# Four chained graph layers on eight cores: another arithmetic split in the GRU pipeline and a new instruction order on all four engines

## The chip, the cores and the metric

The kernel runs on all 8 cores of one Trainium2 chip. The metric is device time in microseconds of the slowest core. The engines are PE (TensorE), ACT (ScalarE), DVE (VectorE), POOL (GpSimd) and SP (SyncE, which here only issues DMAs). Each engine works through its own list in order; semaphores join the lists.

## The reference, cut to what matters

`x` is 64 graphs of 128 nodes by 128 features, `adj` 64 matrices of 128x128. Four layers follow each other, each with a residual, and each begins with `h = relu(layernorm(x))`. The change touches the first one. Over all 64 graphs runs a chain in which a 128x128 weight matrix is the state of a GRU:

```
score = x @ pool_p / |pool_p|;  vals, idx = top_k(score, 128)
x_hat = x[idx] * tanh(vals)[:, None]
r = sigmoid(x_hat W_ir' + W W_hr' + b);  z = sigmoid(...)
n = tanh(x_hat W_in' + b_in + r * (W W_hn' + b_hn))
W = (1 - z) * n + z * W
out = A @ (x @ W)
```

With 128 nodes and k = 128 the top-k is a full sort by score. Layer 1 goes through the nodes one after the other, each node a gated cell that reads its neighbours' states. Layers 2 and 3 are graph convolutions with small dense products.

## The kernel before, in words

Every core runs the whole 64-step GRU chain, as the state goes from graph to graph, and keeps the result of every eighth step (`own` steps, t = 7, 15, ..., 63). These eight graphs are its part of all later layers. Some cores need more sweeps in layer 1 than others (the data decide), so the cores end at different times.

The GRU part is a software pipeline. `pipeline(total, steps)` goes through rounds s = 0, 1, ...; in each round it goes through its list of (lag, step) pairs and emits `step(s - lag)`. So a lag says in which round a step of graph t stands, and the place in the list says where in the round. Each of the four engines has its own list of pairs; there is no other scheduler. Before the change the GRU cell has lag `GRU = 9`: graph t's cell runs in round t + 9, and graph t + 9 is loaded and normalised beside it. I call the cell of graph u "step u".

The work of a graph, in order: DVE `stats_a`, `aggregate_a` (mean and variance); POOL `rstd_a` for two graphs at a time (add, power); DVE `mean_rstd_a` for two graphs (-mean times rstd); ACT `relu_a` (h = relu(rstd x - mean rstd)); DVE `score_a`; ACT `tanh_score`; PE `spread` (turn the score column into rows); DVE `rank`, `picks` (a permutation matrix times tanh score); PE `pick_rows`; ACT `copy_xa`; PE `gru_in_r/z/n` (input products). The cell itself: PE `gru_kept` (W_hr times z W) and `gru_state` (W_hr times m) end the r sum; ACT `sig_r`; DVE `gate_n` (hn_s), `gate_n2` (pre_s); ACT `tanh_n`; DVE `new_m` (m_s = (1 - z) n), from which the next step's `gru_state` starts. Beside it: ACT `sig_z` with 1 - z as a second instruction (omz_s), POOL `gate_z` (zw_s = z W), DVE `new_w` (w_s), PE `gru_state_w` (n and z sums).

Rarer steps share the rounds. For each own graph: `turn_w`, `copy_wn`, `layer0`, `x1`, `stats_b`, `aggregate_b`, `rstd_b`, `mean_rstd_b`, `relu_b`, `turn_h`, `copy_ht`. The preparation of layer 1: `row_sums`, `scale_low` (low_s, normalised adjacency), the store of low_s to a scratch in DRAM and 32 DMAs of `links` back from it, on SP; POOL `mask_links`, which waits for all 32; DVE `link_flags`; `prep_chains`, `chain_copies` count how many sweeps layer 1 needs. `all_more` (on PE inside `first_lane`) then reads the four counts `more_i` into registers of each engine with `load_more`, a sequencer's instruction (TENSOR_LOAD) followed by two register operations for each count. `first_inputs` starts layer 1's gate inputs; `adj_eps` and `fold_weights` prepare layers 2 and 3.

## Time and profile before

| | |
|---|---|
| median of 3 runs | 295.4 us (294.38 to 295.94) |
| the profiled execution | 294.64 us |
| its span, core 6, the slowest of 8 (281.3 to 292.7) | 292.7 us |
| busy: PE / DVE / ACT / POOL | 267.3 / 219.0 / 211.3 / 95.1 us |
| the GRU cell's largest single group, POOL zw_s x64 | 29.3 us busy |

Times below are microseconds from the start of core 6's span, durations of groups in ns. `L608` is a line of the kernel before. A matmul of f32 operands stands as two instructions with two weight loads (PEld); PE and PEld overlap. The granted clock 1.00 is 2.4 GHz, 0.50 is 1.2 GHz. A "q" behind an engine's name is its sequencer, whose instructions don't count as busy. Rows with a bracket tell how long the engine was idle and what ended it.

### The profile page before, as it was taken

Reading aid. Unit: us, or ns where it says so; the run is one execution under the profiler, and the core shown is the slowest. Engines: PE = TensorE matmul, PEld = TensorE weight load, DVE = VectorE, ACT = ScalarE, POOL = GpSimd, SP = SyncE. Lnnn points to the kernel's source line nnn. Section 1 sums busy time; section 2 is a strip of 40 time slices with the busy share of each in tenths; the row PEclk is TensorE's granted clock in tenths of the full one; section 3 lists DMA queues with packets and bytes.
Section 4 is the critical chain, followed back from the end, with each engine's and each line's share of the span. In section 5 each row is a group of like instructions: output and inputs, shape, how many; then the busy total and the mean of one; then the engine's idle time right before and its main releaser. Section 6 shows DMA issues by size and latency. Waiting matters only on the chain. (4 is left out here: it accounts for less than half of the span.)

```text
span 292.7 us, 7928 instructions; the slowest of 8 cores (281.3 to 292.7 us)
## 1 busy us (share of the span) xinstructions
PE 267.3 (91%) x2079; PEld 251.1 (86%) x2079; DVE 219.0 (75%) x1061; ACT 211.3 (72%) x763; POOL 95.1 (32%) x209
## 2 busy tenths in 40 slices
PE   3599999999999999999999995899899898985994
PEld 3499998999899999999998994898899798975883
DVE  2589999999899999998999864255555555575595
ACT  2479997998899999999988883465364564441873
POOL 4246344436446553444253121000000000031681
PEclk9999999999999999999999998799999999997999
DMA  5589100310200000000000000000000000000003
GB/s 124 154 203 259 28 3 2 83 26 15 65 2 2 2 3 2 1 3 0 3 1 3 0 3 1 0 2 2 13 9 0 11 11 4 16 6 3 1 0 82
DMA packets 18910, 8.44 MB, mean 29 GB/s; under 512 B 4373, under 2 KB 18856, under 8 KB 18856
## 3 DMA queue, kind: packets, MB, share of 16 engines
q1 hardware_dynamic: 18836, 7.81, 10.9%
q8 instruction: 22, 0.36, 0.5%
q14 instruction: 32, 0.26, 0.3%
q10 hardware_dynamic: 20, 0.00, 0.0%
HBM read 6.37 MB, written 1.05 MB: 25 GB/s over the span
## 5 line engine op out<-in xcount | busy, mean ns | idle before, releaser
L1178 PE MATMUL bank<-xa_s,w_t 128*128 128x128 f32 x384 | 69.1, 287 | 0.6 <-DVE pre_s L898 0.3
L1178 PEld LDWEIGHTS bank<-xa_s,w_t 128*128 128x128 f32 x384 | 57.6, 200 | 2.3 <-DVE pre_s L898 1.0
L512 POOL TENSOR_TENSOR zw_s<-z_s,w_s 128x128 f32<-128x128 f32 x64 | 29.3, 459 | 67.7 <-ACT z_s L617 67.5
L1178 PE MATMUL bank<-w_s,w_t 128*128 128x128 f32 x258 | 43.7, 292 | 0.0
L1178 PEld LDWEIGHTS bank<-w_s,w_t 128*128 128x128 f32 x258 | 33.8, 191 | 1.4 <-DVE w_s L912 0.2
L741 ACT ACTIVATE r<-bank 128x128 f32<-128x128 f32 x40 | 11.1, 278 | 32.3 <-PE bank L1178 32.3
L631 ACT ACTIVATE h_a<-x_res,rs_a 128x128 f32<-128x128 f32 x64 | 30.8, 482 | 3.8 <-DVE rs_a L865 3.8
L892 DVE SCALAR_TENSOR_TENSOR hn_s<-bank,bcol,r_s 128x128 f32<-128x128 f32 x64 | 22.3, 348 | 10.8 <-ACT r_s L608 6.6
L540 POOL TENSOR_TENSOR x_res<-x_res,h_own 128x256 f32<-128x256 f32 x4 | 2.9, 752 | 75.0 <-DMA h_own<-h_rows 75.0
L1178 PE MATMUL bank<-m_s,w_t 128*128 128x128 f32 x126 | 26.9, 295 | 0.1
L473 POOL TENSOR_TENSOR rs_a<-rs_a,mhalf 128x2 f32<-128x2 f32 x32 | 25.8, 805 | 2.5
L1221 PE MATMUL bank<-pick,h_a 128*128 128x128 f32 x128 | 25.2, 280 | 0.0
L1178 PE MATMUL bank<-zw_s,w_t 128*128 128x128 f32 x126 | 25.0, 280 | 0.0
L617 ACT ACTIVATE z_s<-bank,z_bias 128x128 f32<-128x128 f32 x64 | 23.5, 367 | 0.9 <-PE bank L1178 0.5
L1182 PE MATMUL bank<-ident,gate_in 128*128 128x128 f32 x120 | 23.2, 277 | 0.7 <-ACT gate_in L698 0.7
L608 ACT ACTIVATE r_s<-bank 128x128 f32<-128x128 f32 x64 | 17.7, 277 | 7.5 <-PE bank L1178 6.3
L898 DVE SCALAR_TENSOR_TENSOR pre_s<-bank,bcol,hn_s 128x128 f32<-128x128 f32 x64 | 22.4, 350 | 1.0
L850 DVE BATCH_NORM_STATS2 st_a<-x_res 128x6 f32<-128x128 f32 x64 | 18.4, 289 | 6.2 <-DMA x_res<-in_x_dram 6.2
L1213 PE MATMUL bank<-ident,score 128*128 128x128 f32 x64 | 18.0, 281 | 5.3 <-DVE junk L871 5.3
L878 DVE SCALAR_TENSOR_TENSOR junk<-bank,score,below 128x128 f32<-128x128 f32 x64 | 22.1, 345 | 0.9 <-PE bank L1213 0.9
L639 ACT ACTIVATE th<-score,rpn 128x1 f32<-128x1 f32 x64 | 18.7, 292 | 4.5 <-DVE junk L871 4.0
L887 DVE TENSOR_SCALAR pick<-iota,cnt,th 128x128 f32<-128x128 f32 x64 | 21.8, 341 | 0.0
(210 smaller groups left out, 756.1 us busy)
## 6 DMA issues: line engine op xcount, KB each, us to landing
x_res<-in_x_dram SPq DMA_DIRECT2D x15, 256.0 KB, 5.7
adj_s<-in_adj_dram SPq DMA_DIRECT2D x4, 128.0 KB, 4.6
adjn_scr<-low_s SPq DMA_DIRECT2D x1, 512.0 KB, 4.0
out_dram<-o_s SPq DMA_DIRECT2D x4, 128.0 KB, 2.6
h_own<-h_rows SPq DMA_DIRECT2D x24, 16.0 KB, 1.8
x_res<-in_x_dram SPq DMA_DIRECT2D x2, 128.0 KB, 2.6
w<-in_L_gnn_W_dram SPq DMA_DIRECT2D x2, 128.0 KB, 2.2
w_nat<-in_L_gnn_W_ih_dram SPq DMA_DIRECT2D x1, 192.0 KB, 3.2
```

Source lines behind the costliest of these rows:

```text
L473: g_.tensor_tensor(rs_a[:, both, 1:2], rs_a[:, both, 0:1], mhalf[:, 0:2].rearrange("p (a b) -> p a b", b=1), ALU.pow).then_inc(rsA, 1)
L512: g_.tensor_tensor(zw_s[:, :], z_s[:, :], w_s[:, t % 2, :], ALU.mult).then_inc(zo_done, 1)
L617: a.activation(z_s[:, :], bZ[:, 0:P], ACT.Sigmoid, bias=z_bias[:, t:t + 1]).then_inc(z_done, 1)
L631: a.activation(h_a[:, u, :], x_res[:, t, :], ACT.Relu, bias=rs_a[:, u, 2:3], scale=rs_a[:, u, 1:2]).then_inc(hA, 1)
L639: a.activation(th[:, t % UN, :], score[:, t % UN, :], ACT.Tanh, scale=rpn[:, 0:1]).then_inc(th_done, 1)
L878: v.scalar_tensor_tensor(out=junk[:, 1, u, :], in0=bSB[:, 0:P], scalar=score[:, u, :], in1=below[:, :], op0=ALU.subtract, op1=ALU.is_gt, a ...
L887: v.tensor_scalar(pick[:, u, :], iota[:, :], cnt[:, u, :], th[:, u, :], ALU.is_equal, ALU.mult).then_inc(pick_done, 1)
L892: v.scalar_tensor_tensor(out=hn_s[:, :], in0=bN[:, P:2 * P], scalar=bcol[:, 5:6], in1=r_s[:, :], op0=ALU.add, op1=ALU.mult).then_inc(hn_do ...
L898: v.scalar_tensor_tensor(out=pre_s[:, :], in0=bN[:, 0:P], scalar=bcol[:, 2:3], in1=hn_s[:, :], op0=ALU.add, op1=ALU.add).then_inc(pre_done, 1)
L1178: return mm(out_, l, r, start=start, stop=True, skip_group_check=True)
L1182: return mm(out_, in_, ident[:, :], start=start, stop=True, is_transpose=True, skip_group_check=True)
L1221: ins = mm(bXA[:, 0:P], h_a[:, u, :], pick[:, u, :], start=True, stop=True)
```

## The change

- `mean_rstd_a` and the scale of `relu_a` go: relu(rstd (x - mean)) = rstd relu(x - mean). POOL makes -mean (`minus_mean_a`) for two graphs, ACT computes relu(x - mean). rstd enters at the score (DVE `score_rstd`, two graphs), and at the pick values (POOL `tanh_rstd`, two graphs). `tanh_score` now takes two graphs at once. For own graphs ACT also makes `hn_own`.
- m_s becomes (z - 1) n, in one DVE scalar_tensor_tensor; omz_s goes; W = z W - m; the r product takes negated weights `whr_neg`.
- The n sums alternate between two banks (`bN0`, `bN1`); `layer0` moves from its own bank to columns 384:512 of `bW`, so `turn_h(g)` waits for `x1` of graph g + 1.
- `GRU` is 8, six slots instead of four (`UN`), `scale_low` in four parts of two graphs instead of two of four, `link_flags` in one instruction instead of two, the first loads of x in pairs, eight more idle-time matmul instructions at the start.
- All four lists have new lags and a new order.

```diff
-UN = 4
+UN = 6
-        SUM_AT, TURN_AT, SPREAD_AT, SCALE_AT, CLEAR_AT, WEIGHTS_AT = 9, 10, 16, 20, 9, 22
-        LOW_AT, MASK_AT, CHAIN_AT, EPS_AT, COUNT_AT = 26, 31, 32, 62, 61
-        GRU = 9
+        SUM_AT, TURN_AT, SPREAD_AT, SCALE_AT, CLEAR_AT, WEIGHTS_AT = 9, 10, 16, 17, 9, 22
+        LOW_AT, MASK_AT, CHAIN_AT, EPS_AT, COUNT_AT = 25, 31, 32, 62, 61
+        GRU = 8
...
-            sp.wait_ge(s_low, 2)
+            sp.wait_ge(s_low, NP)
...
+            def minus_mean_a(t, p):
+                both = slice(t % UN - 1, t % UN + 1)
+                pool.wait_ge(mvA, t + 1)
+                need(pool, hA, t - UN + 1)
+                g_.tensor_tensor(rs_a[:, both, 2:3], mv_a[:, both, 0:1], minus1[:, 0:2].rearrange("p (a b) -> p a b", b=1),
+                                 ALU.mult).then_inc(nmA, 1)
+            def tanh_rstd(t, p):
+                both = slice(t % UN - 1, t % UN + 1)
+                pool.wait_ge(th_done, p + 1)
+                need(pool, pick_done, t - UN + 1)
+                g_.tensor_tensor(thr[:, both, :], th[:, both, :], rs_a[:, both, 1:2], ALU.mult).then_inc(thrA, 1)
...
-            pipeline(T, [(GRU, gate_z), (GRU + 5, own(rstd_b)),
-                         (1, second(rstd_a)), (3, pool_norm), (0, clear_links),
-                         (0, mask_links), (0, mask_low), (0, fold_constants)])
+            pipeline(T, [(GRU, gate_z), (4, second(tanh_rstd)), (4, clear_links), (4, pool_norm), (0, fold_constants),
+                             (0, second(minus_mean_a)), (2, mask_low), (0, mask_links), (1, second(rstd_a)), (GRU + 4, own(rstd_b))])
...
-                act.wait_ge(z_done, t + 1)
-                need(act, m_done, t)
-                a.activation(omz_s[:, :], z_s[:, :], ACT.Copy, scale=-1.0, bias=1.0).then_inc(omz_done, 1)
...
-            pipeline(ROUNDS, [(GRU, chain(sig_r)), (6, chain(tanh_score)), (GRU, chain(sig_z)), (GRU, chain(tanh_n)), (7, chain(copy_xa)), (4, chain(relu_a)),
-                             (1, chain_copies), (GRU + 1, own(copy_wn)), (GRU + 7, own(relu_b)), (0, first_lane), (GRU + LATE, but_last(copy_ht)), (GRU + 8, last(copy_ht)), (0, all_more),
-                             (6, copy_weights1), (0, copy_weights2), (0, prep_copies), (0, fold_weights)])
+            pipeline(ROUNDS, [(GRU, chain(sig_r)), (GRU, chain(sig_z)), (3, first_lane), (2, chain(relu_a)), (GRU, chain(tanh_n)),
+                             (6, chain(copy_xa)), (0, prep_copies), (2, own(scale_own)), (GRU + 12, own(relu_b)), (1, chain_copies),
+                             (0, copy_weights2), (GRU + 22, last(copy_ht)), (0, fold_weights), (GRU + 13, but_last(copy_ht)),
+                             (10, all_more), (GRU + 1, own(copy_wn)), (3, chain(second(tanh_score))), (3, copy_weights1)])
...
-                v.tensor_tensor(m_s[:, :], omz_s[:, :], n_s[:, :], ALU.mult).then_inc(m_done, 1)
+                v.scalar_tensor_tensor(out=m_s[:, :], in0=z_s[:, :], scalar=1.0, in1=n_s[:, :], op0=ALU.subtract,
+                                       op1=ALU.mult).then_inc(m_done, 1)
...
-            pipeline(ROUNDS, [(GRU, chain(gate_n)), (2, chain(second(mean_rstd_a))), (GRU + 6, own(mean_rstd_b)), (GRU, chain(gate_n2)), (6, chain(rank)), (0, chain(stats_a)),
-                             (GRU, chain(new_m)), (1, chain(aggregate_a)), (GRU, chain(new_w)),
-                             (6, chain(picks)), (5, chain(score_a)),
-                             (GRU + 2, own(x1)), (GRU + 3, own(stats_b)), (GRU + 4, own(aggregate_b)),
-                             (2, pool_square), (7, biases), (0, biases1), (0, r_biases), (0, row_sums), (0, adj_eps), (0, scale_low), (0, link_flags),
-                             (0, more_sweeps), (0, fold_weights), (0, all_more)])
+            pipeline(ROUNDS, [(2, r_biases), (GRU + 4, own(stats_b)), (GRU + 9, own(mean_rstd_b)), (8, adj_eps), (2, biases1),
+                             (3, chain(score_a)), (0, fold_weights), (GRU, chain(gate_n)), (3, chain(second(score_rstd))),
+                             (GRU + 4, own(aggregate_b)), (GRU, chain(gate_n2)), (0, chain(stats_a)), (5, chain(rank)),
+                             (1, all_more), (GRU, chain(new_m)), (0, chain(aggregate_a)), (GRU, chain(new_w)), (5, chain(picks)),
+                             (2, scale_low), (2, pool_square), (0, row_sums), (4, biases), (0, more_sweeps), (GRU + 2, own(x1)),
+                             (0, link_flags)])
...
+                pe.wait_ge(x1_done, min(g + 2, G))
                 pe.wait_ge(s_lowm, g + 1)
                 turn(bW[:, P:2 * P], h_b[:, g, :], ident[:, :])
...
-            pipeline(ROUNDS, [(GRU, chain(gru_state)), (GRU, chain(gru_state_w)), (GRU - 1, chain(gru_in_r)), (6, chain(spread)),
-                             (7, chain(pick_rows)), (1, prep_chains), (GRU - 1, chain(gru_in_z)), (GRU - 1, chain(gru_in_n)),
-                             (GRU + 1, own(turn_w)), (GRU + 2, own(layer0)), (GRU + LATE, but_last(turn_h)), (GRU + 8, last(turn_h)),
-                             (0, prep_turns), (0, count_chains), (0, fold_weights), (GRU - 1, chain(gru_kept)),
-                             (6, turn_weights1), (0, turn_weights2), (0, first_lane)])
+            pipeline(ROUNDS, [(GRU, chain(gru_state)), (5, chain(spread)), (GRU, chain(gru_state_w)), (GRU, chain(gru_state_z)),
+                             (GRU + 13, but_last(turn_h)), (3, turn_weights1), (1, prep_chains), (GRU + 2, own(layer0)),
+                             (GRU + 1, own(turn_w)), (0, fold_weights), (GRU - 1, chain(gru_in_n)), (6, chain(pick_rows)),
+                             (1, count_chains), (0, prep_turns), (GRU - 1, chain(gru_bias_r)), (GRU - 1, chain(gru_in_r)),
+                             (0, turn_weights2), (GRU - 1, chain(gru_in_z)), (GRU + 12, last(turn_h)), (8, first_lane),
+                             (GRU - 1, chain(gru_kept))])
```

## Rows read from the trace of the kernel before

**Rows 1.** Tile view of r_s: min/median/max ns, first and last start.
```profile
L608 ACT ACTIVATE r_s<-bank x64: 266/278/278, 16.7 to 176.4; 128x128 f32<-128x128 f32 x64
```
**Rows 2.** Windows: stretch, length, busy by engine, clock, DMA share, GB/s.
```profile
100.00:120.00 20.00, 20.00 (x171) 19.14 (x169) 18.48 (x99) 19.22 (x73) 8.49 (x19) 1.00 0.01 3
...
180.20:187.00 6.80, 6.03 (x29) 5.65 (x27) 2.26 (x10) 2.33 (x7) 0.75 (x2) 0.50 0.00 0
...
200.00:220.00 20.00, 18.65 (x160) 18.08 (x159) 11.19 (x44) 11.02 (x49) 0.00 (x0) 1.00 0.04 9
```
**Rows 3.** Timeline, a quiet step: start, length, engine, line, operation.
```profile
105.37 0.28 ACT L608 ACTIVATE r_s<-bank 128x128 f32<-128x128 f32 x1
...
106.88 0.27 DVE L905 TENSOR_TENSOR m_s<-omz_s,n_s 128x128 f32<-128x128 f32 x1
...
107.21 0.30 PEld L1178 LDWEIGHTS bank<-m_s,w_t 128*128 128x128 f32 x2
...
107.74 0.28 ACT L608 ACTIVATE r_s<-bank 128x128 f32<-128x128 f32 x1
```
**Rows 4.** Timeline of the step before it.
```profile
104.24 0.28 DVE L905 TENSOR_TENSOR m_s<-omz_s,n_s 128x128 f32<-128x128 f32 x1
...
104.84 0.30 PEld L1178 LDWEIGHTS bank<-m_s,w_t 128*128 128x128 f32 x2
```
**Rows 5.** Lines, 20 to 180 us: busy us, mean ns, idle before.
```profile
L620 ACT ACTIVATE omz_s<-z_s 128x128 f32<-128x128 f32 x63 | 19.5, 310 | 2.0
...
L905 DVE TENSOR_TENSOR m_s<-omz_s,n_s 128x128 f32<-128x128 f32 x63 | 17.7, 280 | 1.8 <-ACT n_s L625 1.1
L871 DVE SCALAR_TENSOR_TENSOR junk<-h_a,p_bc 128x128 f32<-128x128 f32 x59 | 17.1, 290 | 0.0
...
L958 DVE SCALAR_TENSOR_TENSOR ae_s<-ident,eps,at_s 128x256 f32<-128x256 f32 x4 | 1.9, 479 | 0.0
```
**Rows 6.** Timeline: a POOL power beside the two-input w_s.
```profile
170.64 0.60 POOL L480 TENSOR_TENSOR rs_b<-rs_b,mhalf 128x1 f32<-128x1 f32 x1
...
170.85 0.29 DVE L912 TENSOR_TENSOR w_s<-m_s,zw_s 128x128 f32<-128x128 f32 x1
```
**Rows 7.** Timeline: from the last scale_low to the first flags.
```profile
49.58 0.69 DVE L967 TENSOR_TENSOR low_s<-adj_s,dinv_bc 128x512 f32<-128x512 f32 x1
...
74.11 0.29 POOL L521 TENSOR_SCALAR_AFFINE_SELECT links<-links 128x128 f32<-128x128 f32 x1 [0.72 <-DMA links<-adjn_scr]
...
77.87 0.29 DVE L978 TENSOR_SCALAR link_flag<-links 128x128 bf16<-128x128 f32 x1 [0.68 <-POOL links L521]
```
**Rows 8.** Timeline of the start: weight turns, first copied product.
```profile
10.83 1.51 PEld L1189 LDWEIGHTS bank<-ident,w_nat 128*128 128x128 f32 x7
...
13.81 0.28 ACT L647 ACTIVATE xa_s<-bank 128x128 f32<-128x128 f32 x1
```
**Rows 9.** Timeline between the last w_s and layer 1's first r.
```profile
178.42 0.29 DVE L912 TENSOR_TENSOR w_s<-m_s,zw_s 128x128 f32<-128x128 f32 x1 [0.26 <-DVE m_s L905]
...
180.42 0.23 PEld L1182 LDWEIGHTS bank<-ident,bias 128*128 128x128 f32 x1
180.59 0.29 DVE L916 TENSOR_TENSOR x_res<-x_res,bank 128x128 f32<-128x128 f32 x1 [1.87 <-PE bank L1275]
...
181.27 1.06 PE L1178 MATMUL bank<-xc,w_t 128*128 128x128 f32 x4
...
182.56 0.49 ACT L683 ACTIVATE h_b<-x_res,rs_b 128x128 f32<-128x128 f32 x1 [0.37 <-DVE rs_b L928]
...
182.96 0.60 ACT L698 ACTIVATE gate_in<-bank,bias 128x128 f32<-128x128 f32 x2
...
185.11 0.28 ACT L741 ACTIVATE r<-bank 128x128 f32<-128x128 f32 x1 [0.68 <-PE bank L1178]
```
**Rows 10.** Source view of L356, the register loads of load_more.
```profile
L356 PEldq TENSOR_LOAD <-more_i x4: 295/306/492, 176.2 to 178.3; - x4
...
L356 ACTq TENSOR_LOAD <-more_i x4: 274/280/471, 179.4 to 181.3; - x4
```

More of the change, by code:

```diff
@@ L144, in graph_layers @@
         hn_s, pre_s, zw_s = sb("hn_s", [P, P]), sb("pre_s", [P, P]), sb("zw_s", [P, P])
-        omz_s, m_s = sb("omz_s", [P, P]), sb("m_s", [P, P])
+        m_s = sb("m_s", [P, P])
         wn_s = sb("wn_s", [P, 2, P])
@@ L173, in graph_layers @@
         s_pload, s_hload, s_brload = sem("pool_vector_loaded"), sem("hold_loaded"), sem("r_bias_loaded")
-        s_xload = [sem(f"x_loaded{i}") for i in range(T // CHUNK + 1)]
+        s_xload = [sem(f"x_loaded{i}") for i in range(T // CHUNK + 2)]
         s_wt_ps, s_wt_sb = sem("w_turned"), sem("w_turned_copied")
@@ L613, in sig_z @@
                 need(act, zo_done, t)
-                need(act, omz_done, t)
+                need(act, m_done, t)
                 if t == 0:
@@ L630, in relu_a, with scale_own, tanh_score @@
                 u = t % UN
[L631 to L639 removed]
+                a.activation(h_a[:, u, :], x_res[:, t, :], ACT.Relu, bias=rs_a[:, u, 2:3]).then_inc(hA, 1)
+            def scale_own(t, g):
+                act.wait_ge(rsA, t // 2 + 1)
+                act.wait_ge(hA, t + 1)
+                need(act, xa_ps, t - STRIDE + 1)
+                a.activation(hn_own[:, :], h_a[:, t % UN, :], ACT.Copy, scale=rs_a[:, t % UN, 1:2]).then_inc(hO, 1)
+            def tanh_score(t, p):
+                both = slice(t % UN - 1, t % UN + 1)
+                act.wait_ge(sc_done, t // 2 + 1)
+                need(act, thrA, (t - UN + 1) // 2)
+                if t == 1:
+                    act.wait_ge(s_const, 12)
+                a.activation(th[:, both, :], score[:, both, :], ACT.Tanh, scale=rpn[:, 0:1]).then_inc(th_done, 1)
             def copy_xa(t):
                 act.wait_ge(xa_ps, t + 1)
[L644 removed]
+                need(act, xa_used, t - XN + 1)
                 need(act, out_ps, own_last(t - XN + 1))
@@ L871, in score_a, with score_rstd @@
                 v.scalar_tensor_tensor(out=junk[:, 0, u, :], in0=h_a[:, u, :], scalar=1.0, in1=p_bc[:, :], op0=ALU.mult,
-                                       op1=ALU.mult, accum_out=score[:, u, :]).then_inc(sc_done, 1)
+                                       op1=ALU.mult, accum_out=raw[:, u, :]).then_inc(sc_raw, 1)
+            def score_rstd(t, p):
+                both = slice(t % UN - 1, t % UN + 1)
+                dve.wait_ge(sc_raw, t + 1)
+                dve.wait_ge(rsA, p + 1)
+                need(dve, sp_ps, t - UN + 1)
+                need(dve, th_done, (t - UN + 1) // 2)
+                v.tensor_tensor(score[:, both, :], raw[:, both, :], rs_a[:, both, 1:2], ALU.mult).then_inc(sc_done, 1)
             def rank(t):
@@ L891, in gate_n @@
                 dve.wait_ge(r_done, t + 1)
-                v.scalar_tensor_tensor(out=hn_s[:, :], in0=bN[:, P:2 * P], scalar=bcol[:, 5:6], in1=r_s[:, :],
+                v.scalar_tensor_tensor(out=hn_s[:, :], in0=bN[t % 2][:, P:2 * P], scalar=bcol[:, 5:6], in1=r_s[:, :],
                                        op0=ALU.add, op1=ALU.mult).then_inc(hn_done, 1)
@@ L897, in gate_n2 @@
                 need(dve, n_done, t)
-                v.scalar_tensor_tensor(out=pre_s[:, :], in0=bN[:, 0:P], scalar=bcol[:, 2:3], in1=hn_s[:, :],
+                v.scalar_tensor_tensor(out=pre_s[:, :], in0=bN[t % 2][:, 0:P], scalar=bcol[:, 2:3], in1=hn_s[:, :],
                                        op0=ALU.add, op1=ALU.add).then_inc(pre_done, 1)
@@ L911, in new_w @@
                 need(dve, z_ps, t)
-                v.tensor_tensor(w_s[:, (t + 1) % 2, :], m_s[:, :], zw_s[:, :], ALU.add).then_inc(w_ready, 1)
+                v.tensor_tensor(w_s[:, (t + 1) % 2, :], zw_s[:, :], m_s[:, :], ALU.subtract).then_inc(w_ready, 1)
             def x1(t, g):
                 dve.wait_ge(out_ps, g + 1)
-                v.tensor_tensor(x_of(g), x_of(g), bO[:, 0:P], ALU.add).then_inc(x1_done, 1)
+                v.tensor_tensor(x_of(g), x_of(g), bW[:, 3 * P:4 * P], ALU.add).then_inc(x1_done, 1)
             def stats_b(t, g):
@@ L974, in link_flags @@
                 if hop == 0:
-                    for lane in both_lanes:
-                        dve.wait_ge(s_masked, LANES * m + lane + 1)
-                        need(dve, s_pow_ps, HOPS * m)
-                        v.tensor_scalar(link_flag[:, lane, :], link(lane, m, m), 0.0, None, ALU.not_equal).then_inc(s_flag, 1)
+                    dve.wait_ge(s_masked, LANES * (m + 1))
+                    need(dve, s_pow_ps, HOPS * m)
+                    v.tensor_scalar(link_flag[:, :, :], links[:, link_at[m]::link_at[NBK], :], 0.0, None, ALU.not_equal).then_inc(s_flag, 1)
             def more_sweeps(t):
@@ L1274, in layer0 @@
                 need(pe, x1_done, g)
-                mm(bO[:, 0:P], xa_s[:, t % XN, 1, :], wn_s[:, g % 2, :], start=True, stop=True).then_inc(out_ps, 1)
+                mm(bW[:, 3 * P:4 * P], xa_s[:, t % XN, 1, :], wn_s[:, g % 2, :], start=True, stop=True).then_inc(out_ps, 1)
             def turn_h(t, g):
```

115 lines of the change are left out of this document (62 added, 53 removed).

## The prediction

> **What bounds the kernel now.** I read the r gate's tile first. Its 64 instructions start between 16.7 and 176.4 us, so 63 GRU steps take 159.7 us, 2.535 each [rows 1]. That is over half the span and the only long stretch that the change touches. The windows say that PE, DVE and ACT are all nearly full there (20.00, 18.48 and 19.22 us of 20) [rows 2], so the page alone does not tell whether an engine or the loop through them is the limit. The timeline does. In a quiet step r_s goes from 105.37 to 107.74, 2.37 us, and nothing on its path waits: m_s ends at 107.15, the weight load for the next r product starts 0.06 later, r_s follows [rows 3]. In the step before, m_s ended at 104.52 and the load started at 104.84, because PE still had another graph's work ahead of it [rows 4]. So the loop's own latency is 2.37 us, and 159.7 - 63 x 2.37 = 10.4 us are collisions in the four in-order lists. That is all an order can win in the GRU stretch. No quiet step is shorter, so removed work off the path gives nothing by itself.
>
> After the last w_s (end 178.71) comes a serial passage to layer 1's first r at 185.11, 6.40 us [rows 9]. Everything behind it (layers 1 to 3, some 107 us) keeps its code.
>
> **The change part by part.**
>
> *The loop.* r_s, hn_s, pre_s, n_s stay on the path. m_s was a tensor_tensor of 280 ns; it becomes a scalar_tensor_tensor over two SBUF tiles, and the nearest row of that kind, the score, takes 290 [rows 5]: +0.01 x 63 = +0.6. Floor of the stretch: 63 x 2.38 = 149.9 us.
>
> *Taken off ACT.* omz_s (310 ns [rows 5]) and half of the score tanhs go. ACT is on the path only where it is late for r_s. Same answer for DVE: score_rstd takes mean_rstd's place, one for one. Negated weights, own-h scaling and the pair loads of x cost nothing inside the stretch, as ACT has more than 0.3 us a step to spare without omz_s. If that cover were gone they cost under 0.5 us in all.
>
> *The orders.* Against the quiet step I laid the new lists by hand. PE: state (m), then spread in the gap before w_s is ready, n, z, then the next graph's n product, which the second n bank frees from waiting for pre_s, pick_rows, r, z, kept. It fits in 2.38 except in rounds with turn_h (three more passes, about 0.1 us late, 7 times: 0.7). Before, such a round had 0.32 - 0.06 = 0.26 us [rows 3, 4]. DVE: hn, score_rstd, pre, stats, rank, m, aggregate, w, picks, score fits as before, with about 0.24 us of slack before the next hn_s. Row sums (4 rounds, 0.09 late each) and four quarter-size scale_low (about 0.1 each and one of 0.3) take 0.9 together; two scale_low of 0.69 us [rows 7] cost more before. fold_weights on PE and DVE, once: 0.6. For what I can't see I leave 1.3 (0 to 6; I take little, since each remaining wait I could place had slack).
>
> *A wait that grows.* mask_links for the first block waits for all 32 link DMAs. Before, the last scale_low started at 49.58 and ended at 50.27, and the mask could start at 74.11, 23.84 us later, on an idle POOL; the flags behind it then held DVE for 0.68 [rows 7]. Now scale_low ends in round 22 (step 14) instead of 21 (step 12), while the mask stays in round 31, now with step 23. From step 15's r_s, scale_low ends at +0.3; the mask starts at +24.1 and gate_z of step 24 behind it on POOL at +24.4. Without the wait gate_z would stand at 9 x 2.4 + 1.1 = +22.7. It holds zw_s back by 1.7, and zw_s is read by gru_kept, which PE has ahead of the next gru_state, with 0.15 of slack: +1.5 us (1.0 to 2.0, by the DMAs).
>
> GRU stretch: 149.9 + 0.7 + 0.9 + 0.6 + 1.5 + 1.3 = 154.9, against 159.7: **-4.8** (from -8 to -1).
>
> *The POOL pair.* minus_mean and tanh_rstd are two small additions per two graphs, in POOL's idle time. With six slots the power no longer waits for relu_a and moves beside w_s, whose end opens n and z. A power of 0.60 us began at 170.64 and a w_s in the middle of it still took 0.29 [rows 6]: cost 0. The Trainium skill (SBUF — State Buffer, "SBUF: two separate sides") says that a DVE instruction with two SBUF inputs and a GpSimd one that reads SBUF exclude each other on a shared port pair for the whole instruction. By that rule w_s would sit behind the power in every second step. This row of the trace disagrees; the rule's outcome stands below as a rival.
>
> *The start.* The first picks need weight turns and copies ahead of them now (copy_weights1 comes at lag 3, tanh_score of two graphs behind it on ACT, biases on DVE in round 4), while the weights are turned about 2 us earlier than the 10.83 of before, when spread(0) stood in front. I get the first xa_s at 14.2 instead of 13.81 [rows 8], and r_s(0) at 16.9: **+0.2** (-0.7 to +0.9).
>
> *The end of the stretch.* Three things move here.
> 1. turn_h of the seventh own graph now waits for x1 of the eighth (180.59 to 180.88 [rows 9]), and x1 stands behind the last adj_eps (479 ns [rows 5]) on DVE. Counted from the end of the last w_s: x1 +2.5 to +2.8, turn_h(6) +2.85.
> 2. PE's four register loads move from the wait for the last w_s (starts at 176.2 to 178.3 [rows 10]; with the last one's 0.3 and its register operations 2.7 us) to between turn_h(6) and first_inputs: +2.85 to +5.5. first_inputs then takes what it took, 180.42 to 182.33: +7.4.
> 3. ACT's four loads (starts at 179.4 to 181.3, in the same way 2.3 us [rows 10]) lay in the wait behind wn_s. Now all_more has lag 10 (round 82), behind the gate inputs (round 81) and ahead of relu_b of the last own graph (round 83). Gate inputs from +7.45, loads from +7.7 to +10.0, relu_b at +10.0. Before it stood at 182.56 - 178.71 = +3.85. From relu_b to r takes 2.55 as before [rows 9]. So r at +12.55 instead of +6.40: **+6.1**.
>
> What hid both sets of loads is gone, and nothing else is late enough to cover them. Bounds: +4.6, if the clock stays at 2.4 GHz there (7 passes and the last 2.55 us ran in a stretch granted 0.50, 1.2 GHz [rows 2], behind a PE that had waited for w_s; faster passes give back about 1.5); above, PE now idles longer, and another 6.8 us at 0.50 in layer 1, where it is busy 18.65 of 20 us [rows 2], could cost up to half of that: +6.1 + 3.4. I take 6.1.
>
> **Sum.** Against the profiled execution's own 294.64: +0.2 - 4.8 + 6.1 = +1.5, 296.1. The median of the runs shown is 0.8 above that execution, so 296.9.
>
> **The rivals.**
> - *The orders win and the end is cheap.* The GRU stretch loses nothing unseen and fold hides (153.0, -6.7), the clock stays up at the end (+4.6): -1.9, so 293.5. For it: 2.37-us steps are common already. Against it: the clock fell in this very gap before.
> - *The loads overlap.* The sequencers read their registers while waiting anyway, and only the x1 wait remains (+0.9 with adj_eps): 295.4 + 0.2 - 4.8 + 0.9 = 291.7. For it: PE's loads began at 176.2, before its last products were through. Against it: in program order they now stand behind a wait that ends at +2.85, and relu_b behind them.
> - *New waits in the loop.* The gaps I call enough are 0.05 to 0.2 us wide; if half the steps miss by 0.1, the stretch gives -1.8 only: 299.9. It decides from about 3 us of unseen waits on.
> - *The clock stays low longer* into layer 1: about +2.5 on the forecast, 299.4.
> - *The shared pair.* If w_s waited for the power's end, half a microsecond in 32 steps: +16, 312.9. Rows 6 speak against it.
> - *The change does not do what it says* (the steps stay at 2.53): -0.3 instead of -4.8, 301.4; the second n bank and the lighter ACT speak against that.
>
> **How the numbers follow.** Forecast 0.44 (own range 295.2 to 298.6), orders and cheap end 0.16, overlap 0.08, new waits 0.15, clock 0.12, shared pair 0.02, no effect 0.03. A measurement tells 0.5% (1.5 us) from no change, so "faster" is below 293.9: 0.08 + 0.12 of the 0.16 = 0.20. "Slower" is above 296.9: 0.15 + 0.12 + 0.05 + 0.16 of the forecast's = 0.48. Same: 0.32. Range: 292.6, below the cheap end but above the overlap case, to 300.2, which takes in new waits and the clock.
>
> **What would show it.** Right: 64 r_s over 154 to 156 us, most steps at 2.37 to 2.39; one step near r_s 24 longer by about 1.5, with POOL's mask released by the DMA; TENSOR_LOADs of PE between turn_h(6) and first_inputs, ACT's ahead of the last h_b, and 11 to 13 us from the last w_s to layer 1's first r. Wrong: that passage at 7 us; w_s longer than 0.3 beside a power; steps of 2.5 spread evenly. The forecast falls if the passage takes under 10 or the stretch over 158.

## The result and the profile after

The changed kernel takes 298.72 us (median of 8 runs, 296.57 to 300.13); the kernel before, run beside it, takes 294.82 (294.22 to 295.94). Ratio 1.0124, 95% interval 1.0085 to 1.0163: slower by 1.2%; the two medians lie 3.9 us apart. One of the eight runs (298.80) fell into a slower state of the chip, in which the cores of one die run longer at a lower granted clock; the ratio leaves it out. The profiled execution took 298.64 us.

All rows of after in this section come from its one profiled execution. Its cores and, from the page of its slowest core, core 3, TensorE's granted clock and the busy tenths of PE in 40 slices:

```profile
core 3: 296.6 us, clock 0.957
core 6: 292.0 us, clock 0.962
...
PE   6699999999799999999999963699899998996993
...
PEclk9999999999889999999999995579999999997998
```

Core 6 was the slowest before (292.7) and is 0.7 us faster in this execution. Core 3 went from 290.9 to 296.6 and sets its time. Over the eight runs the slowest core is core 6 four times (295.2 to 298.1), core 3 three times (296.3 to 296.8) and core 7 once. Only the profiled execution has a trace, so what core 6 loses in the others is not shown. The two cores have the same code, so comparing them here shows what the prediction missed. PEclk shows two places on core 3: slices 11 and 12 (about 80 us) and slices 25 to 27 (about 179 to 196 us).

**The GRU stretch.** Tile view of r_s (min/median/max ns, first and last start), core 6 and then core 3, to be read against [rows 1]:

```profile
L636 ACT ACTIVATE r_s<-bank x64: 277/278/279, 16.8 to 171.5; 128x128 f32<-128x128 f32 x64
...
L636 ACT ACTIVATE r_s<-bank x64: 277/278/280, 16.8 to 174.1; 128x128 f32<-128x128 f32 x64
```

Core 6 takes 154.6 us for its 63 steps and core 3 157.4. Before they took 159.7 and 160.3. A quiet step of core 6, from the timeline (compare [rows 3]):

```profile
112.71 0.28 ACT L636 ACTIVATE r_s<-bank 128x128 f32<-128x128 f32 x1 [0.19 <-PE bank L1216]
...
114.22 0.29 DVE L942 SCALAR_TENSOR_TENSOR m_s<-z_s,n_s 128x128 f32<-128x128 f32 x1
...
114.56 0.30 PEld L1216 LDWEIGHTS bank<-m_s,whr_neg 128*128 128x128 f32 x2
...
115.09 0.28 ACT L636 ACTIVATE r_s<-bank 128x128 f32<-128x128 f32 x1 [0.46 <-PE bank L1216]
```

The step takes 2.38 us. From the end of m_s (114.51) to the weight load is 0.05, as in the quiet step of before (0.06). Of the 63 steps of core 6, 39 now take 2.40 us or less, where 18 did before.

**The mask.** Timeline of core 3 (POOL, the next r) and behind it the windows of two stretches (length, busy by engine, clock, DMA share, GB/s); compare [rows 7]:

```profile
78.22 0.29 POOL L549 TENSOR_SCALAR_AFFINE_SELECT links<-links 128x128 f32<-128x128 f32 x1 [2.86 <-DMA links<-adjn_scr]
78.47 0.45 POOL L540 TENSOR_TENSOR zw_s<-z_s,w_s 128x128 f32<-128x128 f32 x1
...
78.98 0.49 PE L1216 MATMUL bank<-zw_s,w_t 128*128 128x128 f32 x2 [2.03 <-POOL zw_s L540]
...
79.73 0.28 ACT L636 ACTIVATE r_s<-bank 128x128 f32<-128x128 f32 x1 [2.43 <-PE bank L1216]
...
83.75 0.28 ACT L636 ACTIVATE r_s<-bank 128x128 f32<-128x128 f32 x1 [0.88 <-PE bank L1216]
...
76.00:80.00 4.00, 1.97 (x18) 1.78 (x17) 2.19 (x13) 1.57 (x7) 1.71 (x6) 0.99 0.41 94
80.00:83.40 3.40, 3.40 (x19) 3.34 (x18) 2.57 (x13) 1.70 (x7) 1.85 (x6) 0.50 0.20 38
```

zw_s waits behind the mask and the mask for its DMAs. On core 3 the step (from the r_s of graph 24 to that of graph 25) is 4.41 us, 2.03 over a quiet one. Then PE, which had stood for 2 us, is granted half its clock for 3.4 us, and the next step takes 4.02 (79.73 to 83.75). On core 6 the mask waited 2.04 us, the step took 3.61 and the clock stayed at 1.00. The wait differs from core to core, since the DMAs do: on cores 0, 2 and 3 that step is 4.88, 4.56 and 4.41 us and the clock fell behind it; on the other five it is 3.17 to 3.94 and the clock stayed. The next step takes 4.00 to 4.03 us on the three and 2.39 on the five: the clock costs 1.6.

**The end of the stretch.** Timeline of core 6 and its tile view of the register loads; compare [rows 9, 10]:

```profile
173.30 0.29 DVE L950 TENSOR_TENSOR w_s<-zw_s,m_s 128x128 f32<-128x128 f32 x1
...
175.87 0.28 DVE L954 TENSOR_TENSOR x_res<-x_res,bank 128x128 f32<-128x128 f32 x1
...
176.37 0.18 PEld L1332 LDWEIGHTS bank<-ident,h_b 128*128 128x128 f32 x1 [1.53 <-issue]
...
179.33 0.18 PEld L1220 LDWEIGHTS bank<-ident,bias 128*128 128x128 f32 x1 [2.35 <-issue]
...
181.12 0.62 ACT L730 ACTIVATE gate_in<-bank,bias 128x128 f32<-128x128 f32 x2 [3.42 <-PE bank L1216]
183.78 0.49 ACT L715 ACTIVATE h_b<-x_res,rs_b 128x128 f32<-128x128 f32 x1 [2.02 <-issue]
...
186.32 0.28 ACT L774 ACTIVATE r<-bank 128x128 f32<-128x128 f32 x1 [0.68 <-PE bank L1216]
...
L364 PEldq TENSOR_LOAD <-more_i x4: 297/307/496, 176.4 to 178.6; - x4
L364 ACTq TENSOR_LOAD <-more_i x4: 272/275/472, 181.1 to 183.0; - x4
```

The two holes are marked "issue" (2.35 and 2.02 us), and the loads fill them. From the end of w_s (173.59) to r is 12.73 us here and 12.73 to 12.77 on all eight cores; before it was 6.4 to 6.6 on six of them and 5.7 on the two (5 and 7) that kept their clock through it.

**Layer 1's first sweep.** ACT's timeline, the first three r of core 3, and the window of its stretch at half clock:

```profile
189.00 0.28 ACT L774 ACTIVATE r<-bank 128x128 f32<-128x128 f32 x1 [0.68 <-PE bank L1216]
193.18 0.28 ACT L774 ACTIVATE r<-bank 128x128 f32<-128x128 f32 x1 [1.42 <-PE bank L1216]
197.70 0.28 ACT L774 ACTIVATE r<-bank 128x128 f32<-128x128 f32 x1 [1.15 <-PE bank L1216]
...
179.00:196.00 17.00, 10.90 (x48) 10.07 (x49) 2.77 (x12) 4.79 (x16) 0.74 (x2) 0.50 0.01 1
```

Two r make a sweep: 8.71 us, where core 3 took 5.98 before. Core 6 took 6.43 (6.67 before). The clock is at 0.50 for 17.0 us on core 3 (6.8 before) and 13.7 on core 6. The balance of core 3 is: start +1.0, stretch -3.0, its last step -0.2, passage +6.2, layer 1 +2.0 (first sweep +2.7, the rest of it -0.7), finish -0.2, together +5.7 (rounded). That of core 6 is: start +0.1, stretch -5.0, last step -0.2, passage +6.3, first sweep -0.2, the rest of layer 1 -1.0, finish -0.7, together -0.7. So the code behind the first sweep, which the change leaves as it is, ran 1.7 us shorter on core 6. The rest of layer 1 is 0.2 to 1.0 us shorter on all eight cores; the runs do not say why.

### The profile page after: what moved, and what is told of

The parts are those of the page before. It is cut to its first block and busy times, and to the rows that moved or that the text cites. A ratio compares the mean times of both kernels' runs of the same rounds, so it can differ in the third digit from the quotient of the medians.

```text
span 296.6 us, 8104 instructions; the slowest of 8 cores (282.7 to 296.6 us)
## 1 busy us (share of the span) xinstructions
PE 268.7 (91%) x2087; PEld 254.7 (86%) x2087; DVE 218.0 (74%) x1059; ACT 180.0 (61%) x676; POOL 103.1 (35%) x274
## 3 DMA queue, kind: packets, MB, share of 16 engines
HBM read 6.37 MB, written 1.05 MB: 25 GB/s over the span
## 5 line engine op out<-in xcount | busy, mean ns | idle before, releaser
L1216 PE MATMUL bank<-xa_s,w_t 128*128 128x128 f32 x384 | 67.7, 284 | 0.1
L1216 PEld LDWEIGHTS bank<-xa_s,w_t 128*128 128x128 f32 x384 | 55.2, 197 | 0.4 <-ACT xa_s L679 0.4
L1216 PE MATMUL bank<-w_s,w_t 128*128 128x128 f32 x258 | 40.6, 280 | 0.0
L774 ACT ACTIVATE r<-bank 128x128 f32<-128x128 f32 x40 | 11.1, 278 | 32.1 <-PE bank L1216 32.1
L1216 PE MATMUL bank<-zw_s,w_t 128*128 128x128 f32 x126 | 27.8, 303 | 2.0 <-POOL zw_s L540 2.0
L1216 PE MATMUL bank<-m_s,whr_neg 128*128 128x128 f32 x126 | 28.8, 310 | 0.3 <-DVE m_s L942 0.2
L656 ACT ACTIVATE h_a<-x_res,rs_a 128x128 f32<-128x128 f32 x64 | 24.9, 391 | 3.4 <-POOL rs_a L482 3.4
L494 POOL TENSOR_TENSOR rs_a<-rs_a,mhalf 128x2 f32<-128x2 f32 x32 | 23.4, 732 | 2.5
L1216 PEld LDWEIGHTS bank<-zw_s,w_t 128*128 128x128 f32 x126 | 19.1, 191 | 4.4 <-POOL zw_s L540 3.8
L924 DVE TENSOR_SCALAR pick<-iota,cnt,thr 128x128 f32<-128x128 f32 x64 | 22.7, 355 | 0.0
L1216 PEld LDWEIGHTS bank<-m_s,whr_neg 128*128 128x128 f32 x126 | 19.0, 190 | 3.0 <-DVE m_s L942 0.7
```

The lines of the kernel that those rows point to most:

```text
L494: g_.tensor_tensor(rs_a[:, both, 1:2], rs_a[:, both, 0:1], mhalf[:, 0:2].rearrange("p (a b) -> p a b", b=1), ALU.pow).then_inc(rsA, 1)
L656: a.activation(h_a[:, u, :], x_res[:, t, :], ACT.Relu, bias=rs_a[:, u, 2:3]).then_inc(hA, 1)
L924: v.tensor_scalar(pick[:, u, :], iota[:, :], cnt[:, u, :], thr[:, u, :], ALU.is_equal, ALU.mult).then_inc(pick_done, 1)
L1216: return mm(out_, l, r, start=start, stop=True, skip_group_check=True)
```

## The experiments

Unless a text says otherwise, each is the kernel after with one thing changed. Ratios are to the kernel before, run beside them.

**1. The loads where there is room.** PE's four loads move to the end of round 71, and ACT's to just behind copy_wn, ahead of the seventh graph's relu_b.

```
-                             (10, all_more), (GRU + 1, own(copy_wn)), (3, chain(second(tanh_score))), (3, copy_weights1)])
+                             (GRU + 1, own(copy_wn)), (0, all_more), (3, chain(second(tanh_score))), (3, copy_weights1)])
...
+            def counts(t):
                 if t == T + GRU - 1:
                     load_more(pe, more, range(NBK))
...
-                             (GRU - 1, chain(gru_kept))])
+                             (GRU - 1, chain(gru_kept)), (0, counts)])
```

> The changed kernel with PE's and ACT's register loads put back into the wait for the last states (PE right behind the last cell, ACT behind copy_wn); nothing else. If the loads are what the passage to layer 1 pays for, the last w_s to layer 1's first r takes about 8 us instead of 12.75 (turn_h(6) at +2.6, first_inputs right behind, gate inputs at +5, relu_b at +5.4, r 2.5 later), the 17-us stretch of granted clock 0.50 is shorter, layer 1's first sweep takes 6.0 to 6.7 instead of 8.6, and the whole is 5 to 6.5 us faster than the changed kernel: ratio to the kernel before 0.992 to 0.997. If the wait for x1 of the next own graph or the new order of relu_b were the cost, it stays above 11 us and the time above 297.

Measured: 293.48 us, ratio 0.9957 (0.9928 to 0.9986). The time came out as expected, the passage did not: it takes 9.4 us, not 8. Over 3 us of it came back, so the place of the loads is what had cost them. The rest stayed, because ACT's loads now hold up relu_b of the seventh graph, which turn_h and first_inputs need; the rows stand under 4, whose passage is the same.

**2. ACT's loads alone.** Of the two edits only that of `all_more`; PE's loads stay.

> The changed kernel with only ACT's register loads put back behind copy_wn; PE's stay between turn_h(6) and first_inputs. By the sum each set has its own price: first_inputs still at +5.5, gate inputs at +7.5, relu_b at +7.9 instead of +10.2, r at +10.4. If the two sets overlapped, r would stay at +12.7.

Measured: 295.32 us in one run. Gate inputs at +8.0, last relu_b at +8.5, r at +11.1, each 0.5 to 0.7 later than expected. Moving ACT's loads saves 1.6 us of the passage and PE's a further 1.7. Each engine's set has its own price, and neither hides the other.

**3. The mask two rounds later.** MASK_AT 31 to 33, CHAIN_AT 32 to 34, COUNT_AT 61 to 63.

> The changed kernel with the masks, the flags and the chains they feed two rounds later (MASK_AT 33, CHAIN_AT 34, COUNT_AT 63). My reading: the 3.6-us step (4.4 and 4.0 on the cores whose clock falls right behind it) is POOL waiting for the 32 link DMAs; then all steps around 24 are under 2.75, no core shows a granted clock of 0.50 between 70 and 100 us, the GRU stretch is 153.0 to 153.8 us on every core instead of 154.4 to 157.9, and the time falls by 1.3 to 4 us, ratio 1.000 to 1.008. Rival: the clock falls by itself there, or the wait only moves: the stretch stays above 154.4 on the cores that lost it.

Measured: 295.57 us, ratio 1.0041 (1.0012 to 1.0070). The stretch is 153.9 to 154.7 us on all eight cores, somewhat above the 153.0 to 153.8 expected. The steps around 24 take at most 2.51 us, and no core loses its clock between 70 and 100 us. The passage is 12.75 as in after. Core 3's r_s and its mask, which waits for nothing now:

```profile
L636 ACT ACTIVATE r_s<-bank x64: 277/278/278, 16.8 to 170.8; 128x128 f32<-128x128 f32 x64
...
80.09 0.29 POOL L549 TENSOR_SCALAR_AFFINE_SELECT links<-links 128x128 f32<-128x128 f32 x1
```

On core 3 that is 3.4 us less, more than the 2.03 of its wait: the clock behind it had cost nearly as much.

**4. Both (1 and 3).**

> Both repairs together, loads hidden and masks later. If the two are independent the gains add: GRU stretch 153.4, passage 8, time 6.5 to 9 us under the changed kernel, 289.5 to 292, ratio 0.982 to 0.990. If hiding the loads shifts the bound elsewhere, the sum falls short by 2 us or more.

Measured: 292.68 us, ratio 0.9923 (0.9901 to 0.9945). The passage is still 9.4, and layer 1's first sweep is still 6.7 on four cores and 8.4 to 8.9 on the other four. That is less than expected, by the passage (8 expected). By the medians 1 and 3 gain 5.2 and 3.2 us over after and both together 6.0, 2.4 short of their sum. By the ratios they gain 1.7% and 0.8%, together 2.0%, and the 0.5% that is missing lies within the intervals. So it is not shown whether the two are independent. Core 6, timeline, ACT's loads behind copy_wn and what waits for them:

```profile
L364 ACTq TENSOR_LOAD <-more_i x4: 273/280/472, 173.8 to 175.6; - x4
...
176.16 0.49 ACT L715 ACTIVATE h_b<-x_res,rs_b 128x128 f32<-128x128 f32 x1 [2.11 <-issue]
...
176.71 0.18 PEld L1332 LDWEIGHTS bank<-ident,h_b 128*128 128x128 f32 x1 [2.30 <-ACT h_b L715]
```

**5. The kernel before with its loads late.** Before, with PE's loads directly ahead of first_inputs and ACT's directly ahead of the last relu_b.

```
-                if t == T + GRU:
+                if t == T + GRU + 5:
                     load_more(act, more, range(NBK))
...
                 if t == FIRST_LANE:
+                    load_more(pe, more, range(NBK))
                     first_inputs(0)
-                if t == T + GRU - 1:
-                    load_more(pe, more, range(NBK))
```

> The kernel before with nothing changed but the place of the register loads: PE's directly ahead of first_inputs, ACT's directly ahead of the last relu_b. If uncovered loads cost what stands behind them: PE's 2.7 us push first_inputs from +1.7 to +4.0 after the last w_s, ACT's run beside them, and the two overlap here because relu_b does not wait for the gate inputs; passage to layer 1's first r 8.1 us instead of 6.4, time +1.7 (ratio 1.003 to 1.010, a longer stretch at clock 0.50 included). If register loads were cheap for the engines, 6.4 and no change.

Measured: 296.59 us, ratio 1.0051 (1.0023 to 1.0080). Passage 7.8 instead of 6.4: 1.4 of after's 6.3. The tile view of core 6 shows why not more:

```profile
L356 PEldq TENSOR_LOAD <-more_i x4: 298/304/489, 179.5 to 181.8; - x4
L356 ACTq TENSOR_LOAD <-more_i x4: 272/276/476, 180.2 to 182.0; - x4
```

The two sets run side by side. In after relu_b, and ACT's loads with it, stand behind the gate inputs and so behind PE's loads, and the sets add up.

**6. The arithmetic alone.** Before, with only the cell rewritten: no omz_s, m_s = (z - 1) n, negated weights; lists and banks as they were.

```
-                act.wait_ge(z_done, t + 1)
-                need(act, m_done, t)
-                a.activation(omz_s[:, :], z_s[:, :], ACT.Copy, scale=-1.0, bias=1.0).then_inc(omz_done, 1)
...
-                v.tensor_tensor(m_s[:, :], omz_s[:, :], n_s[:, :], ALU.mult).then_inc(m_done, 1)
+                v.scalar_tensor_tensor(out=m_s[:, :], in0=z_s[:, :], scalar=1.0, in1=n_s[:, :], op0=ALU.subtract,
+                                       op1=ALU.mult).then_inc(m_done, 1)
```

> The kernel before with only the arithmetic of the cell changed (no 1 - z on ACT, m = (z - 1) n, negated r weights), its order kept. If the loop's latency of 2.37 us and the order are the limit, only steps in which ACT came late for r_s shrink: GRU stretch 158.3 to 160.0 us against 159.7, time within 0.5%. If ACT's load were the limit (0.2 us of issue time a step), the stretch falls by 10 us to about 150, ratio 0.965.

Measured: 294.67 us, ratio 0.9983 (0.9949 to 1.0016). The tile view and the window of core 6:

```profile
L610 ACT ACTIVATE r_s<-bank x64: 267/278/281, 16.5 to 176.4; 128x128 f32<-128x128 f32 x64
...
100.00:120.00 20.00, 20.00 (x170) 19.12 (x170) 18.44 (x100) 17.00 (x64) 8.54 (x18) 1.00 0.01 2
```

ACT's busy time falls from 19.22 to 17.00 us of 20 and the stretch does not move: 159.9. PE is still busy for all 20, in the same order. A lighter ACT list alone is worth nothing measurable in the old order.

**7. 1 - z back on ACT.**

> The changed kernel with 1 - z back on ACT behind sigmoid z and m from it, its order kept. Here relu_a stands between z and tanh n in a gap of 0.7 us that it fills; 1 - z (0.30 issue, after waiting for z) pushes n by about 0.35: steps of 2.7 us, GRU stretch about 177. If ACT has room, the stretch stays at 154 to 158. So the arithmetic would be worth little by itself and much as what the order stands on.

Measured: 309.17 us in one run. The median step is 2.66 and the stretch 167.9. The step is nearly the 2.7 expected; the 177 was a slip, as 63 x 2.7 is 170. ACT's timeline on core 6 shows why:

```profile
105.43 0.35 DVE L940 SCALAR_TENSOR_TENSOR pre_s<-bank,bcol,hn_s 128x128 f32<-128x128 f32 x1
105.62 0.31 ACT L650 ACTIVATE omz_s<-z_s 128x128 f32<-128x128 f32 x1
...
105.84 0.39 ACT L661 ACTIVATE h_a<-x_res,rs_a 128x128 f32<-128x128 f32 x1
...
106.13 0.29 ACT L655 ACTIVATE n_s<-pre_s 128x128 f32<-128x128 f32 x1
```

pre_s ends at 105.78 and n_s has to wait for h_a until 106.13. Put back into the new order as it stands, the removed operation costs 0.28 us in the median step. In the old one (6) removing it gains nothing.

**8. One n bank.** Both graphs' n product in the same bank, waiting for the last pre_s.

```
-        bN = (bN0, bN1)
+        bN = (bN0, bN0)
...
-                need(pe, pre_done, t - 1)
+                need(pe, pre_done, t)
```

> The changed kernel with one bank for the n sums (gru_in_n waits for pre_s of the step before, as in the kernel before), its order kept. PE reaches gru_in_n at about 0.93 us into a step and pre_s is read at 1.75, so all behind it (pick_rows, r, z, kept) and the next gru_state are 0.75 us later: steps of 3.1 us, GRU stretch about 195. If the second bank hardly matters, 154 to 158.

Measured: 332.69 us in one run. Most steps take 2.93 to 3.16, the stretch 190.4 to 192.4. PE's hole, core 6:

```profile
106.22 0.49 PE L1216 MATMUL bank<-xa_s,w_t 128*128 128x128 f32 x2 [0.55 <-DVE pre_s L935]
```

The hole of 0.55 is the added time: a step of 2.93 is 0.55 over 2.38. This order needs the second bank.

**9. The end laid out again.** 3, and then: PE loads one register in round 70 and three in round 71; ACT's loads behind relu_b of the seventh graph; the last relu_b ahead of the gate inputs; DVE one load a round from round 69; EPS_AT 62 to 60.

```
-                             (6, chain(copy_xa)), (0, prep_copies), (2, own(scale_own)), (GRU + 12, own(relu_b)), (1, chain_copies),
+                             (6, chain(copy_xa)), (0, prep_copies), (2, own(scale_own)), (GRU + 12, but_last(relu_b)), (GRU + 9, last(relu_b)), (1, chain_copies),
...
-                             (10, all_more), (GRU + 1, own(copy_wn)), (3, chain(second(tanh_score))), (3, copy_weights1)])
+                             (3, all_more), (GRU + 1, own(copy_wn)), (3, chain(second(tanh_score))), (3, copy_weights1)])
...
+            def counts(t):
+                if t == T + GRU - 2:
+                    load_more(pe, more, range(1))
                 if t == T + GRU - 1:
-                    load_more(pe, more, range(NBK))
+                    load_more(pe, more, range(1, NBK))
```

> The kernel after with the masks later (MASK_AT 33, CHAIN_AT 34, COUNT_AT 63) and the end of the stretch re-laid: one of PE's register loads moves to the end of round 70 and three to the end of round 71, ACT's four lie between relu_b(6) and the copies of h of the last own graph, relu_b(7) goes ahead of the gate inputs, DVE issues one load a round behind the picks, adj_eps comes two rounds earlier. Theory (the 6.3 us that the passage grew by are nothing but the lists' order): counted from the end of the last w_s, x1 +1.3, turn_h of the seventh own graph +1.6, first_inputs from +2.05, relu_b(7) +3.2, layer 1's first r at +6.1 with the clock at 0.50 and +5.2 with it at 1.00. That is 3.3 us under the +9.40 of the run with masks later and loads hidden (292.68 us, ratio 0.9923): about 289.3, ratio 0.978 to 0.985. The GRU stretch stays at 153.8 to 154.6, unless the earlier loads hold the last rounds' lists up, +0.3 to +1. Rival (the register loads cost their time wherever they are once the rounds take 2.38 us, so they only move into the stretch): stretch +2 to +2.7, ratio 0.988 to 0.993.

Measured: 287.42 us (6 runs, 286.68 to 288.17), ratio 0.9726 (0.9679 to 0.9774), faster than both kernels and better than expected. The kernel before took 295.56 beside this run and 294.6 to 294.8 beside experiments 1 to 8, 11 and 12; against those the ratio is 0.975. Core 6, timeline and register loads:

```profile
172.91 0.29 DVE L950 TENSOR_TENSOR w_s<-zw_s,m_s 128x128 f32<-128x128 f32 x1
...
176.43 0.49 ACT L715 ACTIVATE h_b<-x_res,rs_b 128x128 f32<-128x128 f32 x1
176.83 0.60 ACT L730 ACTIVATE gate_in<-bank,bias 128x128 f32<-128x128 f32 x2
...
178.98 0.28 ACT L774 ACTIVATE r<-bank 128x128 f32<-128x128 f32 x1 [0.68 <-PE bank L1215]
...
L364 PEldq TENSOR_LOAD <-more_i x4: 301/306/497, 169.7 to 172.1; - x4
L364 ACTq TENSOR_LOAD <-more_i x4: 272/274/474, 173.8 to 175.6; - x4
```

PE's loads now end before the last w_s. r comes at +5.8 us here, +5.7 to +6.6 over the cores, against 9.4 in 4. The passage gained what was expected. What came on top fits the clock: the stretch at 0.50 is 3.4 to 6.8 us long, where it was 10.2 to 13.7 in 4, and the first sweep of layer 1 takes 5.7 to 6.2 instead of 6.7 to 8.9. The GRU stretch pays 0.5 us for the earlier loads on every core: its last step takes 2.89 instead of 2.37. Several edits are bundled here, and no run divides the gain among them.

**10 to 12. Idle products that keep PE busy.** 9 with products that nothing reads (keep_busy): eight of them, three between PE's loads and five behind the last turn, layer 0 and first_inputs (10); three of these five, none between the loads (11); only the three between the loads (12). The expectations speak of nine, but the edit adds eight, and the trace of 10 has eight (16 matmul instructions between 170 and 177 us). The part between the loads, against 9:

```
-                    load_more(pe, more, range(1, NBK))
+                    for m in range(1, NBK):
+                        load_more(pe, more, range(m, m + 1))
+                        if m == 1:
+                            pe.wait_ge(s_rows, NP)
+                        keep_busy(1)
```

> The kernel a7_end_mended and beside it idle matrix products (keep_busy, nothing reads their result) on PE in its waits at the end of the GRU stretch: between its register loads, behind the last weight turn, behind layer 0's last products and behind first_inputs. Theory (the clock falls because PE waits, and the first sweep of layer 1 is long because it starts at 0.50): no stretch at 0.50 between 170 and 195 us or one shorter by half, layer 1's first sweep of r at 5.7 to 6.4 us where it is 6.7 to 8.7 without, and the time 1 to 3 us under a7_end_mended: ratio 0.970 to 0.979. Rival (the added products only stand in front of what the path waits for, and the clock falls all the same): passage +0.2 to +1 longer, same first sweep, 0 to 1 us over a7_end_mended.

> The kernel a7_end_mended (287.4 us, ratio 0.9726) with three of a8_end_kept_busy's nine idle products: one behind the last weight turn, one behind layer 0's last product, one behind first_inputs; none between the register loads. In a8_end_kept_busy the passage was 5.11 us on all cores, but PE then stood 0.8 to 1.4 us in front of layer 2 on cores 1, 3, 4 and 5, with no releaser that the trace shows. Theory A (those gaps come with the nine products and fewer of them do without): the gap is gone; and if these three hold the clock, passage 5.1 and first sweep 5.7, 0.5 to 1.2 us under a7_end_mended, ratio 0.969 to 0.972. Theory B (it is the wait in the register loads, before the last w_s, that brings the clock down): a stretch at 0.50 of 3.4 to 6.8 us begins at 173 to 176 us as in a7_end_mended, passage 5.8 to 6.6, ratio 0.971 to 0.975.

> The kernel a7_end_mended with only the idle products between the register loads at the end of round 71 (three), none in the waits behind the last w_s. Theory B (the wait in the loads brings the clock down): no stretch at 0.50 between 170 and 190 us on most cores, passage 5.1 to 5.3, first sweep 5.7, ratio 0.968 to 0.972. Theory A (the waits behind the last w_s, for wn_s, x1, xc and relu_b, bring it down): a stretch at 0.50 begins later, at 176 to 180 us, and lies in the first sweep of layer 1: passage 5.1 to 5.8, sweep 6.2 to 7.5, ratio 0.972 to 0.976. The gap of PE in front of layer 2, if it comes with the length of PE's code, is there in both runs or in neither.

Measured: 288.12 us, 0.9755 (0.9707 to 0.9803); 288.23, 0.9774 (0.9739 to 0.9809); 287.76, 0.9761 (0.9727 to 0.9795). None differs from 9 by more than the intervals, and none has the gain that the theories forecast. What they do to the clock is clear all the same. In one profiled execution each: with eight no core falls to 0.50 between 170 and 195 us, the passage is 5.1 and the first sweep 5.69 on all eight. With the three between the loads five cores are so (0, 1, 2, 3 and 6), and the other three fall at 175 to 176 us. With the three behind the loads all eight fall, between 173 and 176 us, as in 9. So on most cores it is the wait in the loads that brings the clock down, but not on all.

The 0.6 to 1.5 us that this saves in the passage did not reach the time. Core 4 of the run with eight, PE's timeline ahead of layer 2:

```profile
209.71 0.38 PE L1215 MATMUL bank<-links,zx 128*128 128x128 f32 x1 [0.20 <-DVEq L337]
211.14 0.49 PE L1215 MATMUL bank<-links,zx 128*128 128x128 f32 x3 [1.05 <-issue]
```

In the middle of four equal products PE stands for 1.05 us with no releaser. The same hole is 1.38, 0.83 and 1.11 on cores 1, 3 and 5 and absent on cores 0, 2, 6 and 7. With the three behind the loads (11) the same four have one of 0.5 to 0.8 near there, and cores 0 and 4 one of 0.6 at 197 us; with the three between them (12), cores 3, 4 and 5 have one of 0.3 to 0.8 and core 0 one of 0.2 at 196 us. In 9, and in after, no PE gap over 0.2 us of that kind stands in layer 1. Cores 1, 3, 4 and 5 are those whose second block of graphs needs no further sweeps, so that the code branches past them; cores 0 and 4 are those whose first block needs none. The Trainium skill (Runtime: NRT & Kernel Launch, "Instruction fetch mechanics") says that a taken branch to a page not yet fetched makes the engine wait for a fetch. That fits which cores have a hole and where. It was not isolated, and why a few products far ahead bring it out stays open.

## Why the prediction was right or wrong

*What held.* The forecast was 296.9, the range 292.6 to 300.2 holds 298.72, and "slower" had the largest chance. Its two large terms, a gain in the loop and a larger loss in the passage, are what the rows show. That the number came within 2 us is in part luck: the sum was worked out on core 6 and gave +1.5, while the traced core 6 became 0.7 us shorter and core 3, which I had not worked out, 5.7 longer.

- *Floor.* 2.38 a step: the median step is 2.38, and 39 of core 6's are at or under 2.40. m_s costs 297 ns by its mean, where 290 was taken.
- *Stretch.* 154.9 forecast; 154.6 on core 6, 154.4 to 155.5 on the five cores that kept their clock. The fold step takes 3.11, 0.73 over quiet (0.6 taken). What is left beside floor, mask and fold is 154.6 - 149.9 - 1.2 - 0.7 = 2.8, against 0.7 + 0.9 + 1.3 = 2.9. The 1.3 for what I could not see was a guess, and the sum does not show its parts to be right.
- *The shared pair.* In after, as in [rows 6], the power runs beside w_s:

```profile
102.39 0.72 POOL L494 TENSOR_TENSOR rs_a<-rs_a,mhalf 128x2 f32<-128x2 f32 x1
102.52 0.29 DVE L950 TENSOR_TENSOR w_s<-zw_s,m_s 128x128 f32<-128x128 f32 x1
```

The 63 w_s average 292 ns. By the exclusive lock of the Trainium skill (SBUF — State Buffer, "SBUF: two separate sides") this one would have started at 103.11; it started 0.13 after the power. The trace disagrees, and the rival is out.
- *The end, step by step*, from the end of the last w_s, forecast and core 6: x1 +2.5 to +2.8, came at +2.3 to +2.6; turn_h +2.85, +2.78; first_inputs +5.5, +5.74; gate inputs +7.45, +7.53; last relu_b +10.0, +10.19; r +12.55, +12.73. The term was 6.1 and is 6.2 to 6.4 on the six cores that had lost the clock before too, 7.0 on the two that had kept it. PE's loads held it for 2.9 us and ACT's for 2.7, where 2.7 and 2.3 were taken. Runs 1, 2 and 9 undo the term in parts: ACT's loads 1.6, PE's 1.7, and from 9.4 to about 6 by relu_b, the loads and adj_eps in their new places, which 9 changes together. The rival "the loads overlap" is refuted by the two holes.

*What did not.* The sum gave +1.5 and the medians give +3.9. On core 3, the slowest of the profiled execution, three things were too small. One term goes the other way: what comes behind the passage stood at nothing, because its code is kept, and it is 1.9 us shorter on core 6. The cause stays open.

- *The mask wait*, 1.5 taken (1.0 to 2.0). Over a quiet step it is 0.8 to 2.5 by core, 1.2 on core 6 and 2.0 on core 3. The failed step is that I priced the wait and not what PE's standing still does: on three cores the granted clock fell behind it, and the next step cost 1.6 more. Without that drop the next step takes 2.39. Run 3 takes the wait away, and with it the drop, on every core. The profile of before had shown a drop behind an idle PE at the end of the stretch [rows 2]; I applied it there only.
- *The clock at the end.* "The clock stays low longer" stood as a rival at 0.12, with +2.5 us. It happened on every core in length (13.7 to 17.1 us; before 6.8 on seven cores and no such stretch on core 5), and on core 3 it costs 2.7 us in the first sweep (8.71 against 5.98). On core 6 it cost nothing, as that sweep had been slow before as well. I gave it too little weight: a passage twice as long with PE idle in it was my own forecast.
- *The start.* +0.2 taken for core 6, which came out at 16.8 against 16.7. But the kernel's time is that of the slowest core. Core 3 had its first r_s at 15.8 before and 16.8 after, +1.0; over the cores of before it varied from 15.3 to 16.8. How much of this is the change is not shown: with the same start in its code, core 3 of runs 1 to 4 has its first r_s at 16.1 to 16.8, and with the old start it came at 15.9 and 16.3 in runs 5 and 6.

*A step that only runs could price.* I gave the removed 1 - z no value of its own and the order all of it. Run 6 bears out the first half. Run 7 shows that the order cannot do without it: +13 us on the stretch. The gain of 5 us needs the lighter ACT list and the second bank (run 8, +36 on the stretch). That the rest of it is the order's is argued: no run divides the order from the six slots and from rstd's new places.

## What to carry to other kernels

When a loop's lists are laid out anew, write down also what its last rounds and its one-off steps (register loads, masks, folds) stand behind: here the 5 us won in the loop were more than lost by eight loads and one activation placed after a late wait, and by a mask that waited for its DMAs. Moving them made the same loop 2.5 to 2.7% faster than before instead of 1.2% slower. Price a wait like these in front of TensorE twice, once as itself (0.8 to 2.5 us on one step here) and once as a possible stretch at half clock behind it (1.6 us more on three of eight cores), and on every core that may become the slowest. An operation off the path is worth what the order around it makes of it: removed alone it gave nothing, and put back into the new order as it stood it cost 0.28 us a step.
